# Gated cross-attention and quantised FFN: attention with DMA transposes, gate weights prepared between its tiles

### Which function is being tuned?

```python
def xattn(x, mem, mask, rms_scale, q_w, kv_w, out_w):      # 4 heads of 128, one key/value head
    xn, mn = _rmsnorm(x, rms_scale), _rmsnorm(mem, rms_scale)
    q = jnp.einsum('BTD,NDH->BTNH', xn, q_w)
    k, v = einsum('BSD,cKDH->cBSKH', mn, kv_w)
    q = _apply_rope(q, arange(S, T + S)) * HEAD_DIM ** (-0.5)
    k = _apply_rope(k, arange(S))
    logits = jnp.einsum('BTKGH,BSKH->BKGTS', q, k)
    probs = softmax(jnp.where(mask, logits, MASK_FILL))
    enc = jnp.einsum('BKGTS,BSKH->BTKGH', probs, v)
    return jnp.einsum('BTNH,NHD->BTD', enc, out_w)

def ffn(x, w_gate, w_up, w_down):      # lpbq_dequant: 4 bits, one scale for each 32 inputs
    x = act_qdq(x)                     # 16 bits, one scale from the peak over the whole tensor
    up = act_qdq(x @ lpbq_dequant(w_up).T)
    gate = act_qdq(x @ lpbq_dequant(w_gate).T)
    gate = act_qdq(gate * fixed_qdq_u16(sigmoid(gate)))
    return act_qdq(gate * up) @ lpbq_dequant(w_down).T

# x (2, 2048, 512), mem (2, 128, 512), FFN width 1536, all float32
x = x + tanh(g_xattn) * xattn(_layernorm(x), mem, mask, ...)
x = x + tanh(g_ffn) * ffn(_layernorm(x), ...)
```

### What was edited?

- The normalised row is made with its scale, copied to f16 (ACT) and subtracted from (POOL) in row form; a transposing DMA brings both parts to XTC. The probabilities likewise: POOL normalises and takes the low part, ACT the high part, and a transposing DMA fills PT. The f32 transposes on PE are gone, with what emptied their banks.
- The mask comes into the score bank by a matmul of one row (ONES with MBR) ahead of the scores; the maximum and the exponentials read the bank. There are three score banks, and two output banks in place of one.
- w_gate is read in four groups within the attention. In slots 0, 1 and 2 of every seven, DVE does the block peaks, the scales and the integers of one group; POOL multiplies in slots 3 to 5, ACT takes the high parts and POOL the low ones. Its scale is now of each row instead of the whole tensor, as is w_up's, and is undone when the bank is emptied.
- The setup loads what the first query needs first. The scales of q_w and of the values come from peaks of the factors instead of sums over the products. The statistics of x are taken with bn_aggr, four tiles at a time, between tiles; 1/sqrt is made by DVE's shifts and three Newton steps.
- One Abs pass over w_down (12 pieces) stays in the attention; that over w_up is gone. The tile loop is unrolled on all engines.

```diff
-        EX = view(164 * KB, [2, NH, CTX], F32)
...
+        EX = view(156 * KB, [2, NH, CTX], F32)
+        PR = view(160 * KB, [2, 2, NH, CTX], F16)
+        PT = view(164 * KB, [3, 2, NH, P], F16)
...
+            def root(y, a, t):
+                step(nc.vector.tensor_scalar(t.bitcast(I32), a.bitcast(I32), 1, None, ALU.logical_shift_right))
+                step(nc.vector.tensor_scalar(y.bitcast(I32), t.bitcast(I32), -1.0, 1597463007.0, ALU.mult, ALU.add))
+                for _ in range(3):
+                    step(nc.vector.scalar_tensor_tensor(t, y, -0.5, y, ALU.mult, ALU.mult))
+                    step(nc.vector.tensor_tensor(t, t, a, ALU.mult))
+                    step(nc.vector.scalar_tensor_tensor(y, t, 1.5, y, ALU.add, ALU.mult))
...
+            def x_rows(first, end):
+                t = slice(first, end)
+                dve.wait_ge(steps, n_steps[0])
+                for n in range(first, end):
+                    posted(nc.vector.bn_aggr(MV_X[:, n, :], BN_X[:, n, :]))
+                dve.wait_ge(steps, n_steps[0])
+                step(nc.vector.tensor_scalar(ra[:, t], var_x[:, t], 1.000001, 1e-11, ALU.mult, ALU.add))
+                root(r_x[:, t], ra[:, t], rd[:, t])
+                step(nc.vector.tensor_scalar(r_x[:, t], r_x[:, t], XN_SCALE, None, ALU.mult))
+                step(nc.vector.scalar_tensor_tensor(nmr_x[:, t], mean_x[:, t], -1.0, r_x[:, t], ALU.mult, ALU.mult))
+                for n in range(first, end):
+                    marks[f"row{n}"] = n_steps[0]
...
+            def row_max(m):
...
-                nc.vector.tensor_tensor(SC[:, s], bank4[LB[s]],
-                                        MB[:, b, :].unsqueeze(1).broadcast_to([P, NH, CTX]),
-                                        ALU.add).then_inc(masked, 1)
-                dve.wait_ge(masked, at(m))
-                nc.vector.tensor_reduce(NMX[:, s, :], SC[:, s], axis=AX.X, op=ALU.max,
+                nc.vector.tensor_reduce(NMX[:, m % 2, :], bank4[LB[m % 3]], axis=AX.X, op=ALU.max,
                                         negate=True).then_inc(max_ready, 1)
...
-            def probs_low(c, tt):
-                m, s = c * TPC + tt, tt % 2
-                dve.wait_ge(pt_hi, at(m))
-                nc.vector.scalar_tensor_tensor(PT[:, s, 1], bank4[PB], PROB_SCALE, PT[:, s, 0], ALU.mult,
-                                               ALU.subtract).then_inc(pt_lo, 1)
-
...
+            def gate_blocks(g):
+                dve.wait_ge(ld_w[g], 16)
+                step(nc.vector.tensor_reduce(W_BMAX.rearrange("p t b -> p (t b)"), by_block(W_RAW[g % 2]), axis=AX.X,
+                                             op=ALU.max, apply_absolute_value=True))
...
+            def gate_scales(g):
+                row_powers(g_undo[:, 3 * g:3 * g + 3])
+                if g:
+                    dve.wait_ge(gs_ready, at(3 * g - 1))
+                step(nc.vector.tensor_scalar(W_BSCALE, W_BMAX, 1.0 / QMAX4, TINY, ALU.mult, ALU.max))
+                step(nc.vector.reciprocal(W_RECIP, W_BSCALE))
+                step(nc.vector.tensor_tensor(W_BSCALE, W_BSCALE,
+                                             w_scales.unsqueeze(2).broadcast_to([P, 3, D // BLOCK]), ALU.mult))
+            def gate_ints(g):
+                if g:
+                    dve.wait_ge(st_gl, g * 16)
+                nc.vector.tensor_tensor(by_block(W_QI), by_block(W_RAW[g % 2]), over_block(W_RECIP),
+                                        ALU.mult).then_inc(gq_ready, 1)
+                dve.wait_ge(gq_ready, at(g))
+                nc.vector.tensor_copy(W_QF, W_QI).then_inc(gf_ready, 1)
...
+            for m in range(TILES):
+                if m + 2 < TILES:
+                    row_max(m + 2)
+                if 0 < m < NH + 1:
+                    values_low(1, m - 1)
+                if m > 0:
+                    statistics(m - 1)
+                if m + HEAD_AHEAD < TILES:
+                    rope(m + HEAD_AHEAD)
+                if m + 2 < TILES:
+                    row_inverse(m + 2)
+                if m + 4 * TPC < TILES:
+                    x_stats(m + 4 * TPC)
+                    if m % TPC == TPC - 1:
+                        x_rows(m + 3 * TPC + 1, m + 4 * TPC + 1)
+                g, i = divmod(m, GATE_EVERY)
+                if g < 4 and i < 3:
+                    (gate_blocks, gate_scales, gate_ints)[i](g)
+                if m == M_FIRST + 2 * M_PIECES:
+                    dve.wait_ge(w_summed, at(M_PIECES - 1))
+                    step(nc.vector.tensor_reduce(w_row, M_SUM, axis=AX.X, op=ALU.max), "w_row")
+                if m == TILES - 1:
+                    dve.wait_ge(peaks, PK["w_down"])
+                    power_scale(w_all, w_pow, w_scale, w_undo)
...
+            def norm_row(n):
+                act.wait_ge(xnl_ready, at(n - 2))
+                nc.scalar.activation(XN[:, n % 2, :], H[:, n, :], ACT.Identity, bias=nmr_x[:, n:n + 1],
+                                     scale=r_x[:, n:n + 1]).then_inc(xn_ready, 1)
+                act.wait_ge(xn_ready, at(n))
+                if n >= 4:
+                    act.wait_ge(ld_row[n % TPC], (n // TPC) * 16)
+                nc.scalar.activation(XR[n % 4][:, 0, :], XN[:, n % 2, :], ACT.Copy).then_inc(xnh_ready, 1)
...
+            def exps(m):
+                act.wait_ge(max_ready, at(m))
+                act.wait_ge(prl_ready, at(m - 2))
+                for n in range(NH):
+                    last = nc.scalar.activation(EX[:, m % 2, n, :], bank4[LB[m % 3]][:, n, :], ACT.Exp,
+                                                bias=NMX[:, m % 2, n:n + 1], accum_out=RSUM[:, m % 2, n:n + 1])
+                last.then_inc(exp_ready, 1)
...
+            def probs_high(m):
+                act.wait_ge(norm_ready, at(m))
+                if m >= 2:
+                    act.wait_ge(ld_pt[(m - 2) % 3], ((m - 2) // 3 + 1) * 16)
+                nc.scalar.activation(PR[:, m % 2, 0], EX[:, m % 2], ACT.Copy).then_inc(prh_ready, 1)
...
+            def gate_high(g, i):
+                act.wait_ge(gs_ready, at(3 * g + i))
+                if g and i == 0:
+                    act.wait_ge(st_gh, g * 16)
+                nc.scalar.activation(W_HI[:, i, :], W_RAW[g % 2][:, i, :], ACT.Copy).then_inc(ghi_ready, 1)
...
+            def scores(m):
...
+                c, par, tt, b = place(m)
                 pe.wait_ge(roped, at(c * NH + NH - 1))
-                pe.wait_ge(masked, at(m - 2))
+                pe.wait_ge(exp_ready, at(m - 3))
+                bank = LB[m % 3]
+                nc.tensor.matmul(banks[bank][:, :], ONES[0:1, :], MBR[0:1, b].rearrange("p n s -> p (n s)"),
+                                 start=True, stop=False)
                 for n in range(NH):
-                    nc.tensor.matmul(bank4[LB[s]][:, n, :], QC[:, par, n, tt * P:(tt + 1) * P], KT1[:, b, :],
-                                     start=True, stop=False)
-                    last = nc.tensor.matmul(bank4[LB[s]][:, n, :], QS[:, par, n, tt * P:(tt + 1) * P], KT2[:, b, :],
-                                            start=False, stop=True)
+                    nc.tensor.matmul(bank4[bank][:, n, :], QC[:, par, n, tt * P:(tt + 1) * P], KT1[:, b, :],
+                                     start=False, stop=False)
+                    last = nc.tensor.matmul(bank4[bank][:, n, :], QS[:, par, n, tt * P:(tt + 1) * P], KT2[:, b, :],
+                                            start=False, stop=n == NH - 1)
...
+            for m in range(TILES):
+                if m + HEAD_AHEAD < TILES:
+                    query(m + HEAD_AHEAD)
+                if m < NH:
+                    if m > 0:
+                        pe.wait_ge(steps, marks[f"vwl1{m - 1}"])
+                    values(1, m)
+                output(m)
+                if m + 3 < TILES:
+                    scores(m + 3)
 
...
+            def row_low(n):
+                pool.wait_ge(xnh_ready, at(n))
+                nc.gpsimd.tensor_tensor(XR[n % 4][:, 1, :], XN[:, n % 2, :], XR[n % 4][:, 0, :],
+                                        ALU.subtract).then_inc(xnl_ready, 1)
+            def normalise(m):
+                pool.wait_ge(inv_ready, at(m))
+                nc.gpsimd.tensor_tensor(EX[:, m % 2], EX[:, m % 2],
+                                        RINV[:, m % 2, :].unsqueeze(2).broadcast_to([P, NH, CTX]),
+                                        ALU.mult).then_inc(norm_ready, 1)
+            def probs_low(m):
+                pool.wait_ge(prh_ready, at(m))
+                nc.gpsimd.tensor_tensor(PR[:, m % 2, 1], EX[:, m % 2], PR[:, m % 2, 0],
+                                        ALU.subtract).then_inc(prl_ready, 1)
+            def of_block(v, i):
+                return v[:, i, :].rearrange("p (b e) -> p b e", e=BLOCK)
+            def gate_value(g, i):
+                pool.wait_ge(gf_ready, at(g))
+                nc.gpsimd.tensor_tensor(of_block(W_RAW[g % 2], i), of_block(W_QF, i),
```

(187 more changed lines are left out.)

775 lines of the change are left out of this document (335 added, 440 removed).

### What did one profiled run look like?

One profiled execution on the slowest core, in us unless ns is written; L12 is line 12 of the kernel. 1 busy time (PEld: TensorE's weight loads), 2 busy tenths in 40 slices (PEclk: granted clock), 3 DMA queues, 4 the chain that ended last, 5 costly groups with the idle time before them and its releaser, 6 DMA issues.

```text
span 1224.8 us, 15881 instructions
## 1 busy us (share of the span) xinstructions
PE 1029.7 (84%) x5052; PEld 513.9 (42%) x5052; DVE 967.7 (79%) x1428; ACT 569.2 (46%) x922; POOL 21.1 (2%) x18
## 2 busy tenths in 40 slices
PE   2247999999856999999999999999700299999998
PEld 2025656666532444444444444444300144444443
DVE  6978888898777888888659999999999965555550
ACT  4544454454221222222249999666589622222220
POOL 0220000000000000000000000000000000000000
PEclk9658999999997999999999999999955599999999
DMA  9630211112264666666589997224399534444441
GB/s 312 235 108 18 86 64 61 73 69 78 84 149 104 188 188 188 189 189 188 197 235 299 307 305 260 103 103 154 140 276 345 194 108 172 172 172 171 166 168 44
DMA packets 136809, 204.02 MB, mean 167 GB/s; under 512 B 78017, under 2 KB 90433, under 8 KB 134721
## 3 DMA queue, kind: packets, MB, share of 16 engines
q1 hardware_dynamic: 136768, 203.56, 50.3%
HBM read 109.15 MB, written 76.55 MB: 152 GB/s over the span
## 4 chain that ended last, share of the span: by engine, by line
PE 67%; DVE 17%; issue 10%; ACT 4%; DMA 1%; SPq 1%; DVEq 0%; POOL 0%; ACTq 0%; POOLq 0%
PE bank L1188 41%; PE bank L1216 18%; DVE arena L512 3%; PE bank L1230 3%; ACT arena L921 3%; PE bank L1145 2%; PE bank L1114 1%; DVE arena L487 1%; DVE arena L519 1%; DVE arena L483 1%; DVE arena L527 1%; DVE arena L526 1%; DVE arena L428 1%; DVE arena L495 1%; DMA arena<-in_L_ffn_w_gate 1%
## 5 line engine op out<-in xcount | busy, mean ns | idle before, releaser
L1188 PE MATMUL bank<-arena 128*128 x2304 | 499.9, 380 | 17.7 <-DMA arena<-arena 17.7
L1188 PEld LDWEIGHTS bank<-arena 128*128 128x128 f16 x2304 | 226.0, 98 | 291.6 <-issue 21.3
L1216 PE MATMUL bank<-arena 128*128 128x512 f16 x1008 | 217.7, 379 | 0.0
L993 ACT ACTIVATE arena<-bank 128x512 f32<-128x512 f32 x180 | 110.3, 613 | 226.5 <-PE bank L1188 225.9
L1216 PEld LDWEIGHTS bank<-arena 128*128 128x128 f16 x1008 | 98.6, 98 | 118.9
L1054 ACT ACTIVATE arena<-arena 128x1024 int16<-128x1024 f32 x42 | 48.2, 1148 | 162.8 <-DMA arena<-up_scratch 133.1
L788 DVE SCALAR_TENSOR_TENSOR arena<-arena 128x1024 int16<-128x1024 int16 x48 | 61.4, 1280 | 74.6 <-ACT arena L1054 74.2
L1230 PE MATMUL bank<-arena 128*128 128x512 f16 x144 | 33.1, 395 | 91.8 <-DVE arena L797 91.8
L1145 PE MATMUL bank<-arena 128*128 128x512 f16 x384 | 88.3, 379 | 9.0 <-DVE arena L501 8.8
L615 DVE TENSOR_REDUCE arena<-arena 128x1024 f32 (+1 forms) x48 | 58.4, 1217 | 47.3 <-ACT arena L993 47.3
L1114 PE MATMUL bank<-arena 128*128 128x512 f16 x384 | 91.2, 389 | 1.5 <-issue 1.5
(11 more groups left out here) (177 smaller groups left out, 1251.4 us busy)
## 6 DMA issues: line engine op xcount, KB each, us to landing
arena<-up_scratch SPq DMA_DIRECT2D x84, 512.0 KB, 5.0
gate_scratch<-arena SPq DMA_DIRECT2D x48, 512.0 KB, 2.8
arena<-gate_scratch SPq DMA_DIRECT2D x48, 512.0 KB, 5.1
up_scratch<-arena SPq DMA_DIRECT2D x48, 512.0 KB, 3.6
arena<-in_x SPq DMA_DIRECT2D x8, 1024.0 KB, 14.3
h_scratch<-arena SPq DMA_DIRECT2D x8, 1024.0 KB, 4.7
arena<-h_scratch SPq DMA_DIRECT2D x8, 1024.0 KB, 4.8
out<-arena SPq DMA_DIRECT2D x7, 1024.0 KB, 4.4
```

The costliest lines, as they stand in the source:

```text
L993: nc.scalar.activation(STG[:, k % 3, o % 2, :], banks[o % MM][:, :], ACT.Copy).then_inc(stg_ready, 1)
L1188: last = nc.tensor.matmul(banks[o % MM][:, :], W[:, o, a, k, :], XT[:, cx, x_part, k, :], start=i == 0, stop=i == 3 * KD - 1)
L1216: last = nc.tensor.matmul(banks[par * TPC + tt][:, :], part[:, par, o, tt * P:(tt + 1) * P], WD[:, o // KD, :, a, o % KD, :], start=i == 0 ...
```

### What were the times without the change?

| stage | us | PE | DVE | ACT | POOL | clock | DMA share |
|---|---|---|---|---|---|---|---|
| to the first query matmul | 0 to 83.3 | 21.1 | 63.6 | 45.2 | 18.0 | 0.74 | 0.69 |
| to the first residual | to 119.4 | 29.9 | 30.9 | 14.4 | 0 | 0.85 | 0.04 |
| attention tiles | to 361.5 | 228.1 | 210.8 | 109.7 | 0.4 | 1.00 | 0.26 |
| statistics, first rows quantised | to 379.1 | 0 | 15.5 | 0.2 | 0.4 | 0.56 | 0.53 |
| gate, up and down products | to 1224.8 | 750.6 | 646.9 | 399.7 | 2.4 | 0.94 | 0.58 |

### Did it help?

Change in run time: -2.6%.

The changed kernel took 1193.3 us (median of four runs, 1191.35 to 1195.42) against 1225.8 us: a ratio of 0.9735, 95% interval 0.9718 to 0.9752. That is 32.5 us gained where 68 were forecast, and outside the forecast range of 1133 to 1183 us. The profiled execution took 1193.11 us, its span is 1191.3 us.

The account below looks back on a forecast made before the run. PE fills the steady tiles, DVE close behind; after the change DVE, at about 225 us, becomes the tiles' limit. 1225.7 us less 53 for the setup and 15 for the tiles gives about 1157 us, range 1133 to 1183.

Parts of the forecast that it names:

- The setup: Ahead of the tiles: first query near 36 us instead of 83.3, first residual near 66 instead of 119.4; 53 us gained.
- The sum: Whole kernel: 1225.7 us less 53 and less 15 gives about 1157 us.
- the tiles: First to last residual: 227 to 232 us with bubbles against 242, 10 to 15 us gained.
- The tail: From the last residual to the first gate product: stays as it is, at 17.6 us.
- POOL operations of 1.2 us: POOL's subtractions: 2048 elements took 4.8 us, so 512 cost 1.2 us, and three to five fit in a tile.
- A transposing DMA: Setup, ahead of the first query: four transposing DMAs of about 3.2 us.
- The filling of the pipeline: From first query to first residual: near 36 us to near 66 us.
- DVE as the limit: In the tiles: DVE at about 225 us becomes the limit, above PE's 217 us in all.
- The 225: DVE's work in the tiles: 2.7 us less per tile, gate preparation and row statistics added, about 225 us.
- seven tiles without a query: Kernel before: the last seven tiles have no query left and take 6.4 us each.
- transposing DMAs are hidden: In the tiles: a transposing DMA costs no time, as probabilities are made two tiles ahead.
- strongest way to a slower kernel: Attention: POOL at half speed beside busy DVE, 12 or 9 us tiles, over 60 us more, near 1235 us; slower 0.04.

### Why the direction was right and the size wrong

**Main cause of the outcome.** The kernel gained 32.5 us since its setup is shorter: the first query matmul came at 42.8 us instead of 83.3, and the first residual (DVE's last step on the first tile) at 91.5 instead of 119.4. In the kernel before, the chain that ended last ran there through the load of w_gate and DVE's quantisation of it (start us, us, what):

```profile
10.31 11.31 DMA arena<-in_L_ffn_w_gate
34.04 5.56 DVE arena L361
67.45 4.36 DVE arena L368
```

In the new kernel none of this stands ahead of the first query. This is read from the two traces; no run puts the gate weights back alone. The kernel gained no more since the stretch from the first query to the first residual grew from 36.1 to 48.7 us. It held two hidden delays, both on the row transposes of the second chunk: POOL's change to and from the all-reduce over the partitions, and 1 MB loads of x in the queue of the transposes. With the setup's two all-reduces replaced by copies (which leaves out the maximum over the partitions) and the loads taken from between those transposes, the kernel took 1177.7 us instead of 1193.3 and the first residual came at 76.4 us. This 15.6 us is 43% of the 36 us by which the forecast of 1157 us missed; with them goes what the lower clock cost in that stretch.

**The miss by its terms.** The setup was forecast 25.5 us too short. The sum took 15 us for the tiles, the upper end of its own 10 to 15, and they gave 10.4. The tail, put as unchanged, took 5.0 back.

**Setup: the step that failed.** The forecast put the first query near 36 us and the first residual near 66 us, by a count of DVE steps, POOL operations of 1.2 us and DMAs of 3.2 us (the median of the small transposing DMAs in the kernel before). They came at 42.8 and 91.5 us. Three terms were missing or short:

- Changing POOL between ordinary instructions and the all-reduce costs 6.1 to 6.9 us, with nothing in the trace. The kernel before ran few ordinary instructions on POOL; the new one puts every row's low part there, so POOL changed over to the all-reduce twice and back twice before the second chunk's first row. The Trainium skill, GPSIMD Engine Reference, section "Instruction dispatch", says that the first call to a freshly loaded kernel pays a load of about 6 us with no visible instruction; the gaps here agree in size (6.2, 6.4 and 6.9 us) and in showing nothing, but they come at each change, and that it is such a load is not shown. With the values' all-reduce as a copy, that row's subtraction began at 46.5 us instead of 52.65, and the kernel took 1188.6 us.
- A transposing DMA was priced at 3.2 us. Between loads of 1 MB, that of the second chunk's last row took 7.55 us to land, and one issue 4.2 to 5.6 us. Moving the loads alone gave 0.8 us, no clear difference, and the two copies alone 7.4; both gave 15.6. Two delays on the same rows hide each other in part: with the loads moved alone, the chain still went through POOL's gap, and with the copies alone, through the loads.
- ACT's first instruction waited for the two gates, which landed at 15.2 us behind the big loads. With the small loads first too, the first query came at 34.9 us, where the forecast had it, and the kernel took 1175.2 us.

**The clock, which the forecast did not name.** TensorE's granted clock was 0.50 of full speed (1.2 GHz) from 30.9 to 47.9 us and from 58.1 to 68.3 us, with PE busy for 6.2 of 17.1 and 4.3 of 10.2 us, and 1.00 between and behind. So the same work cost differently from run to run: the fifth query head took 2.75 us at 1.00, and 5.28 at 0.50 in the kernel with the values' all-reduce as a copy. With both edits the clock stayed at 1.00 from 44.9 us on. The lower clock cost 1.5 us with the copies alone and some 3 us with the loads moved alone, and the setup's context matmuls ended 2.3 us later with the copies alone than with both edits, for no edit of theirs. These 6.8 us are most of the 7.4 by which 15.6 exceeds 7.4 and 0.8, so how much the two delays hid each other without the clock stays open.

The filling of the pipeline was short as well: from the first query to the first residual the forecast had 30 us, the kernel before took 36.1, and with all three delays gone it was still 38.4. The kernel before showed this number, and it was not used. In the run with the copies and the later loads the chain goes there through scores, rotation and maximum, the statistics of the fourth chunk's rows on DVE (64.9 to 68.9 us), the normalisation on POOL, the probabilities' transpose, and one block peak of the gate weights (1.7 us) ahead of the residual. What each of these is worth was not tried.

**Tiles: near in sum, wrong in the limit.** The forecast had 227 to 232 us from first to last residual, with DVE as the limit; they took 231.7, the upper end, where its sum had used the lower. PE set the pace: 7.48 us per tile (forecast 7.3, with 0.2 us for the mask matmul that took 0.31), and DVE was busy for 194.4 us, not 225. The 225 does not follow from the forecast's own terms either: 210.8 us before, less 2.7 in each of 32 tiles, plus 24 for the gate weights and 24 for the row statistics, are 172. The forecast also read the kernel before wrongly where it has seven tiles without a query at 6.4 us each: its heads ran five slots ahead, and five tiles had none. What lies above PE's even pace is in a few tiles: the first three took 8.3 to 9.0 us each, and three later ones 9.5, 12.3 and 12.2, some 15 us over 7.48 in all. Here the forecast's step that transposing DMAs are hidden failed too. Of the tiles over 12 us the trace shows the reason. The queue is in order, and the load of a w_down piece in it (L1405) waits for ACT to have finished the piece before (L982):

```profile
179.58 1.16 POOL L1260 TENSOR_TENSOR arena<-arena 128x512 f16<-128x512 f32 x1 [0.21 <-ACT arena L911]
184.01 0.61 ACT L982 ACTIVATE arena<-arena 128x512 f32<-128x512 f32 x1
184.79 0.35 SPq L1405 DMA_DIRECT2D arena<-in_L_ffn_w_down  x1
185.19 1.24 SPq L1361 DMA_TRANSPOSE arena<-arena  x1
190.52 2.05 PE L1112 MATMUL bank<-arena 128*128 128x512 f16 x6 [2.95 <-DMA arena<-arena]
```

The row was ready at 180.7 us, its transpose was issued at 185.2 behind the load, and PE stood from 187.6 to 190.5. The same is seen at 249.8 to 255.5 us. No run took that load away, so this is read from the trace alone.

**Tail: taken as unchanged, and 5 us longer.** The forecast kept the 17.6 us from the last residual to the first gate product; it took 22.6. The twelve transposing loads of the gate weights now wait until the last probabilities are made, since the buffer W of all twelve lies over those of the rows and of the unnormalised probabilities, and are issued from 317.8 to 335.3 us, mostly 1.3 us each. The chain that ended last goes through all of them and then through the first FFN rows, which stood quantised from 330.7 us:

```profile
317.77 1.24 SPq L1329
333.96 1.31 SPq L1329
335.94 6.04 DMA arena<-arena
```

With nine of the loads put between the last tiles, the tail, counted from the last residual's end, fell from 21.9 to 14.7 us, the tiles grew by 7.4 us, and the kernel took 1193.9 us. Some 4 of these 7.4 us are output matmuls at a granted clock of 0.71 behind PE's waits, the rest the waits for the queue: the loads have a price there, and the forecast had put it at nothing.

**The other side.** The forecast's strongest way to a slower kernel was that POOL would run at half its speed beside a busy DVE. It did not come true: 512 elements took 1.05 to 1.21 us on the mean of each of its groups.

### What carries over to other kernels?

When an engine takes over work next to a rare special instruction, price the change between the two kinds, not the instruction: here 0.4 us of all-reduce cost 13 us of POOL's time, 6.2 ahead of it and 6.9 behind. Read the filling of the pipeline from the trace of the kernel before, and do not build it anew from single durations. If work moves to transposing DMAs, everything else in that in-order queue (large loads, and loads that wait for another engine) becomes part of the path, and two delays on the same rows show their worth only when both are taken away. Before adding up what single edits gave, compare the granted clock of the stretch in each run: here 2.5 us of what one edit gave went into twelve matmuls at half the clock.

### What did the runs show of the hardware?

Some small instructions of DVE are held while POOL works. One that normally takes 0.17 us took 0.91 us and ended with POOL's instruction (timeline after):

```profile
116.11 1.05 POOL L1283 TENSOR_TENSOR arena<-arena 128x512 f32<-128x512 f16 x1
116.27 0.91 DVE L329 TENSOR_SCALAR arena<-arena 128x4 int32<-128x4 int32 x1
117.21 0.17 DVE L330 TENSOR_SCALAR arena<-arena 128x4 int32<-128x4 int32 x1
```

Likewise 0.89 us at 80.34 and 1.02 us at 185.47, each to the end of POOL's instruction. The reductions and statistics of 512 elements kept their 0.66 to 0.69 us beside POOL. The Trainium skill, GPSIMD Engine Reference, section "Specifications", says that POOL shares its SBUF interfaces with VectorE, with contention for DVE instructions in a two-port mode or with two SBUF inputs; the trace agrees as far as it goes: operations with two SBUF inputs were held (1.01 us instead of 0.16 at 118.59), and so were operations with one SBUF input and constants, whose mode no view shows. No run here prices it in the kernel's time.
